# Logits beside the second normalisation, the token scatter on a queue of its own, and the first two stages merged, in a two-layer S4D and mixture-of-experts block

## The chip, the cores and the metric

The kernel runs on one core of a Trainium2 chip. The core has five instruction streams: PE (TensorE, matmuls and transposes), DVE (VectorE), ACT (ScalarE), POOL (GpSimd) and SP (SyncE, which here only issues DMAs). The metric is the device time of one execution in microseconds (us); lower is better. The profile covers one execution; its span runs from the first instruction to the last.

## The reference

A block of two layers over T = 4096 tokens of width 256, in float32. Each layer normalises its input, computes a sequence part `s` and a gate `g`, and adds `s * g`.

```python
x = L0_attn_x                                   # (1, 4096, 256)
xn = _layernorm(x)
s = _L0_attn_ref(xn, log_A_real, A_imag, C_re, C_im, log_dt, D, ln_w, ln_b)  # S4D: long convolution, 64 states a channel; skip; layernorm
g = _silu(xn @ weight.T + pooled(xn) @ disha)   # pooled: sums over groups of 64 columns
x = x + s * g
xn = _layernorm(x)
s = _L1_attn_ref(xn, Wqkv, Wo, conv_w)          # "ripple" attention: 8 heads, 13 offsets (0, 1, 2, ... 2048),
                                                #  a 7-tap convolution of v, and a linear attention; times Wo
g = _silu(_L1_ffn_ref(xn, Wg, W1, W2, W3, Ws1, Ws2, Ws3))
x = x + s * g
```

The second gate is a mixture of experts:

```python
scores = softmax(xf @ Wg)                       # 32 experts
weights, indices = top_k(scores, 4)             # 16384 (token, choice) pairs
for e in range(32):                             # at most CAP = 2048 pairs each, in order of the tokens
    out = swiglu(xf[tok], W1[e], W2[e], W3[e]) * w
    y = y.at[tok].add(out)
return y + swiglu(xf, Ws1, Ws2, Ws3)            # the shared expert
```

## The kernel before

Every engine has a stream written by hand; semaphores order the streams, and a stage ends when all five have come to its end, so that the first instruction of a stage waits for the slowest stream of the one before. Tokens are held as 32 blocks of 128 (`NC`, `NJ`). The stages, in order:

- `stage_norm_gate0` (L120): SP loads `X` in quarters. DVE takes the statistics of all 32 blocks, and then normalises each block twice: once into a double buffer `xf`, which PE transposes (L240), and once into `XN`, which is kept. ACT copies each transpose, PE multiplies it with the gate's weights `weff` (L249), and ACT writes silu of the product into `G0` (L215).
- `stage_s4d_constants` (L274): from the S4D parameters, a chain of 128x128 operations of DVE (`tt` L344, `ts` L347), for which ACT computes exp, tanh and the sines. POOL builds the power tables `EAA` and `EAB` beside it.
- `stage_s4d_states`, `stage_scan_and_outputs`: states, scan and outputs of the long convolution.
- `stage_mix0` (L836): layernorm of the outputs, times `G0`, plus `X`; then the second normalisation, in eight groups of four blocks: DVE and ACT normalise, PE transposes (L925), and DVE (L966) and ACT copy the transposes into `XT`, whose columns are kept in another order than they come (strided copies).
- `stage_projections_and_routing` (L991): PE computes the logits for 512 tokens a turn (L1120), ACT copies them to SBUF, PE turns them by 32 transposes (L1126). Loop 1 over 32 blocks: q and v (L1147). Beside it DVE does the softmax, the four best (`max`, `max_index`), and the slot of each pair: one-hot rows, a count along the tokens in log steps, and PE's two matmuls that add up over the 128 partitions. PE does these after block `COUNT_AFTER` of loop 1. Loop 2 over 32 blocks (L1192 on): k, the shared expert, the linear attention's sums, and the convolution's taps on DVE. It begins when DVE has set `settled`, after the list of experts `EXP` (L1360). POOL copies `V` (L1100) in loop 1, and then scatters the tokens' rows to their slots in DRAM: 4 indirect DMAs a block, for `SENT_EARLY = 27` blocks (L1106). SP loads those rows, waits until older ones are sent (L1070), and issues the stores of the shared expert's result `z` (L1072) and of the convolution (L1076).
- `stage_experts_and_attention` (L1432): POOL builds the shift matrices `SH` and the mask, and scatters the last five blocks (L1707); the rest of POOL's work is adding up (L1723). Eight heads of attention, 13 offsets each: PE shifts K and V (L1614), DVE multiplies. Between these, at steps that are worked out in Python, lie 80 "gates" on PE, each of which is the work of two tiles of 128 slots of the experts. `elapsed(t)` is the planner's due time of step t, and `START` the due time at which the first gate is set:

```python
START, END = 52.0, elapsed(STEPS * NH - 1)
def gates_after(t):
    return min(NGR, max(0, 1 + int((elapsed(t) - START) * NGR / (END - START)))) if elapsed(t) >= START else 0
```

- `stage_mix1` (L1799): gathers the experts' results (128 indirect DMAs of POOL) and adds everything up.

Of the kernel before, what the change touches and what calls it, by code (L numbers as in the profile page):

```python
# [15 lines left out]
P = 128  # L16
T, D = 4096, 256
NC = T // P
NST = 64
# [25 lines left out]
SENT_EARLY = 27  # L45
CLEARS = SLOTS // 1024
# [73 lines left out]
def stage_norm_gate0(nc, x, weight, disha, ident, XN, G0, zero, xs_dram):  # L120

    KD = D // P
    with Core(nc) as k:
# [9 lines left out]
        xf = [k.sb(f"a_xf{b}", [P, D]) for b in range(2)]  # L133
        xT = [k.sb(f"a_xT{b}", [P, KD, P]) for b in range(2)]
        tp = [k.ps(f"a_tp{b}", [P, KD, P]) for b in range(2)]
        gp = [k.ps(f"a_gp{b}", [P, D]) for b in range(2)]
        wt = k.ps("a_wt", [P, KD, D])
        x_in = [k.sem(f"a_x_in{i}") for i in range(4)]
        w_in = k.sem("a_w_in")
        pool_link, dve_link = k.sem("a_pool"), k.sem("a_dve")  # L140
        ident_ready = k.sem("a_ident_ready")
        wt_ready, weff_ready = k.sem("a_wt_ready"), k.sem("a_weff_ready")
        var_ready, std_ready = k.sem("a_var_ready"), k.sem("a_std_ready")
        xf_ready = k.sem("a_xf_ready")
        tp_ready, xT_ready = k.sem("a_tp_ready"), k.sem("a_xT_ready")
        gp_ready, g_ready = k.sem("a_gp_ready"), k.sem("a_g_ready")
        with nc.Block() as block:

            @block.sync
            def _(sp):  # L150
                for i in range(4):
                    c0 = i * NC // 4
                    sp.dma_start(X[:, c0:c0 + NC // 4, :],
                                 x[0, c0 * P:(c0 + NC // 4) * P, :].rearrange("(c s) d -> s c d", s=P)
                                 ).then_inc(x_in[i], 16)
                sp.wait_ge(zeroed, 1)
                clear_slots(sp, xs_dram, zero, cleared, 0, 9)
                sp.wait_ge(cleared, 16 * 9)

            @block.gpsimd  # L160
            def _(pool):
                link = Chain(pool, pool_link)
                pool.memset(zero[:], 0.0).then_inc(zeroed, 1)
                make_identity(pool, link, ident[:])
                pool.sem_inc(ident_ready, 1)

            @block.vector
            def _(ve):
                link = Chain(ve, dve_link)
                for i in range(4):  # L170
                    ve.wait_ge(x_in[i], 16)
                    for c in range(i * NC // 4, (i + 1) * NC // 4):
                        ve.bn_stats(stats[:, c, :], X[:, c, :])
# [27 lines left out]
            def _(act):  # L201
# [15 lines left out]
                for b in range(2):  # L217
                    move(b, b)
# [1897 lines left out]
```

## Time and profile before

| | us |
|---|---|
| median of 3 runs | 1507.49 (1504.95 to 1509.70) |
| the profiled execution | 1501.68 |
| its span | 1499.6 |
| busy: DVE, PE, POOL, ACT | 1153.3, 1063.0, 618.4, 480.4 |

No engine is busy for the whole span: DVE 77%, PE 71%. Because the stages follow one another, the page's shares of busy time are means over parts with different limits; each stage is to be read by itself, by what its last stream waited for. The times in the rows are us from the start of the span.

### The profile page before, as it was taken

The page shows a single profiled execution, that of the slowest core. Times are in us where ns is not written, and L with a number is a line of the kernel's source. Part 1 is how long each engine was busy: PE and PEld are TensorE (multiplying, and loading weights), DVE is VectorE, ACT ScalarE, POOL GpSimd, SP SyncE. Part 2 cuts the span into 40 slices and gives each one's busy share as a digit, 9 for nine tenths or more (in the row PEclk, how much of TensorE's full clock was granted, in tenths as well). Part 3 has the DMA queues.
Part 4 walks back from the last instruction along what each step waited for, and adds up shares of the span by engine and source line. Part 5 has one row for each costly group of instructions (what it writes and reads, how often), then busy time and mean ns, then how long its engine had stood idle before and what let it go on. Part 6 is the DMA issues. An engine that isn't in the chain of part 4 may idle for free. (4 is left out here: it accounts for less than half of the span.)

```text
span 1499.6 us, 23737 instructions
## 1 busy us (share of the span) xinstructions
PE 1063.0 (71%) x7440; PEld 801.0 (53%) x7440; DVE 1153.3 (77%) x2080; ACT 480.4 (32%) x975; POOL 618.4 (41%) x480
## 2 busy tenths in 40 slices
PE   3605656455602995999757998989999998667776
PEld 3504545344402484888613666666666766455554
DVE  5587998873578199788768978788988879658776
ACT  2517667110044342233201323223323232233332
POOL 0010000004920035777565270707254361777775
PEclk9858787656856998999979999999999999979988
DMA  9105652899515001454323867677776867367675
GB/s 341 42 24 205 220 203 87 229 292 363 168 62 192 29 1 36 156 174 162 142 98 105 246 191 219 201 223 212 226 236 197 244 200 214 102 207 231 207 215 158
DMA packets 244965, 264.69 MB, mean 177 GB/s; under 512 B 22016, under 2 KB 229248, under 8 KB 242816
## 3 DMA queue, kind: packets, MB, share of 16 engines
q1 hardware_dynamic: 201568, 199.66, 42.8%
q0 software_dynamic: 12288, 33.57, 7.0%
q10 hardware_dynamic: 31008, 30.15, 6.1%
q8 instruction: 59, 0.97, 0.3%
q14 instruction: 42, 0.34, 0.1%
HBM read 166.57 MB, written 96.73 MB: 176 GB/s over the span
## 5 line engine op out<-in xcount | busy, mean ns | idle before, releaser
L1723 POOL TENSOR_TENSOR j_acc<-j_acc,j_pr 128x1024 f32<-128x1024 f32 x80 | 190.5, 2381 | 11.8 <-POOL j_acc L1723 0.4
L1589 PEld LDWEIGHTS j_hp<-j_xT,j_wa 128*128 128x128 f32 x1280 | 156.2, 193 | 9.5 <-issue 4.8
L1589 PE MATMUL j_hp<-j_xT,j_wa 128*128 128x128 f32 x1280 | 156.7, 276 | 0.9 <-ACT j_xT L1650 0.9
L1879 POOL DMA_INDIRECT m_gt<-slots_out,GIDX x128 | 135.7, 1060 | 41.4 <-issue 38.7
L1106 POOL DMA_INDIRECT slots_in<-g_xr,SIDX x108 | 125.1, 1158 | 38.3 <-issue 31.4
L1614 PE MATMUL j_slot<-K,j_sh 128*128 128x512 f32 x224 | 118.5, 646 | 22.0 <-DVE j_prod L1756 12.2
L1723 POOL TENSOR_TENSOR j_acc<-j_pr 128x1024 f32<-128x1024 f32 x8 | 18.8, 2353 | 278.0 <-DVEq L1795 278.0
L1764 DVE TENSOR_REDUCE j_sc<-j_prod 128x32 f32<-128x1024 f32 x104 | 127.7, 1228 | 3.6
L1614 PE MATMUL j_slot<-V,j_sh 128*128 128x512 f32 x224 | 114.2, 628 | 21.4 <-DVE j_pr L1787 17.2
L592 PE MATMUL c_vtp<-ident,c_v 128*128 128x128 f32 x256 | 44.7, 347 | 105.1 <-DVE c_v L519 105.1
L1663 ACT COPY j_ob<-j_op 128x512 f32<-128x512 f32 x80 | 46.9, 586 | 179.0 <-PE j_op L1601 179.0
L1756 DVE TENSOR_TENSOR j_prod<-Q,j_slot 128x512 f32<-128x512 f32 x112 | 72.7, 683 | 35.5 <-PE j_slot L1614 22.1
L1601 PE MATMUL j_op<-j_wb,j_gate 128*128 128x256 f32 x320 | 87.5, 397 | 14.9 <-DVE j_gate L1735 12.6
L592 PEld LDWEIGHTS c_vtp<-ident,c_v 128*128 128x128 f32 x256 | 39.1, 180 | 108.8 <-DVE c_v L519 108.8
L783 POOL TENSOR_TENSOR XN<-XN,e_d 128x512 f32<-128x512 f32 x16 | 20.3, 1269 | 183.3 <-PE e_ytp L737 183.3
L1976 DVE SCALAR_TENSOR_TENSOR m_z<-m_gt,WK,m_z 128x256 f32<-128x256 f32 x128 | 61.6, 481 | 37.4 <-DMA m_gt<-slots_out,GIDX 37.4
L1601 PEld LDWEIGHTS j_op<-j_wb,j_gate 128*128 128x128 f32 x320 | 58.8, 196 | 58.8 <-DVE j_gate L1735 34.1
L1787 DVE TENSOR_TENSOR j_pr<-j_slot,j_far 128x512 f32<-128x512 f32 x112 | 73.6, 687 | 20.0 <-PE j_slot L1614 13.1
L1200 PE MATMUL g_bank<-XT,WS 128*128 128x128 f32 x512 | 66.4, 284 | 19.5 <-DVE g_th L1389 19.5
L1650 ACT COPY j_xT<-j_tp 128x512 f32<-128x512 f32 x80 | 46.9, 586 | 97.4 <-PE j_tp L1575 90.4
L1200 PEld LDWEIGHTS g_bank<-XT,WS 128*128 128x128 f32 x512 | 62.0, 196 | 29.1 <-DVE g_th L1389 28.6
L1614 PEld LDWEIGHTS j_slot<-K,j_sh 128*128 128x128 f32 x224 | 41.1, 206 | 62.1 <-issue 29.6
(305 smaller groups left out, 2475.9 us busy)
## 6 DMA issues: line engine op xcount, KB each, us to landing
j_wa<-in_L_ffn_W_dram SPq DMA_DIRECT2D x320, 128.0 KB, 2.3
slots_in<-zero SPq DMA_DIRECT2D x20, 1024.0 KB, 6.7
j_xs<-slots_in SPq DMA_DIRECT2D x80, 256.0 KB, 3.4
j_wb<-in_L_ffn_W_dram SPq DMA_DIRECT2D x160, 128.0 KB, 2.7
slots_out<-j_ob ACTq DMA_DIRECT2D x80, 256.0 KB, 3.1
v_powers<-c_v SPq DMA_DIRECT2D x16, 1024.0 KB, 4.0
e_table<-padded_taps SPq DMA_DIRECT2D x32, 512.0 KB, 7.2
e_table<-v_powers SPq DMA_DIRECT2D x32, 512.0 KB, 6.8
```

The lines of the kernel that those rows point to most:

```text
L592: last = pe.transpose(vtp[:, m // 4, m % 4, :], V[g % 2][:, m // GH, m % GH, :], ident[:])
L1106: pool.indirect_dma_start(xs_dram, bass.IndirectOffsetOnAxis(SIDX[:, j, n:n + 1], 0), xr[j % RING][:], None, bounds_check=SLOTS - 1, oob_i ...
L1200: last = pe.matmul(hp[b][:, s, m, :], w[:, d, m * P:(m + 1) * P], XT[:, d, j, :], start=(d == 0), stop=(d == KD - 1))
L1589: last = pe.matmul(hp[b][:, i, own], WA[b][:, t, i, d, :], xT[b][:, d, own], start=(d == 0), stop=(d == KD - 1))
L1601: last = pe.matmul(op[:, t, :], gate[b][:, t * P:(t + 1) * P], WB[r][:, t, :], start=True, stop=True)
L1614: pe.matmul(slot[n % NSLOT][:], SH[:, SHIFTS.index(1 << i), :], src[:, h, columns(hf), :], start=True, stop=True).then_inc(moved, 1)
L1723: pool.tensor_tensor(dst, first[:], PR[n % NPR][:], ALU.add).then_inc(folded, 1)
L1756: ve.tensor_tensor(prod[:, columns(hf), :], q[:, columns(hf), :], slot[n % NSLOT][:], ALU.mult).then_inc(taken, 1)
L1764: link(ve.tensor_reduce(SC[:, s, :], prod[:], AX_X, ALU.add))
L1787: ve.tensor_tensor(dst[:, columns(hf), :], slot[n % NSLOT][:], w[:, columns(hf), :], ALU.mult).then_inc(taken, 1)
L1879: pool.indirect_dma_start(gt[b][:, n, :], None, o_dram, bass.IndirectOffsetOnAxis(GIDX[:, j, n:n + 1], 0)).then_inc(got[b], 16)
L1976: return ve.scalar_tensor_tensor(z[:], gt[j % RING][:, n, :], WK[:, j, n:n + 1], z[:], ALU.mult, ALU.add)
```

## The change

The two first stages become one, `stage_norm_gate0_and_constants`. SP loads the S4D parameters ahead of `X`. Each block is normalised once, into `XN`, and PE transposes that; statistics, moments, square root and normalisation go by quarters of eight blocks. The constants' first 14 operations of DVE stand ahead of the statistics, and the rest behind the fourth quarter. Both pairs of sines are asked for together. ACT keeps the gate's product by a copy, and the silu of `G0` is taken at the start of the scan stage.

```diff
+                statistics(0)
+                for q in range(QUARTERS):
+                    own = slice(q * QC, (q + 1) * QC)
+                    moments_to_scale(ve, link, stats[:, own, :], mean[:, own], rstd[:, own], tmp[:, own])
+                    ve.sem_inc(var_ready, 1)
...
+                        normalise(0)
+                    if q + 1 < QUARTERS:
+                        statistics(q + 1)
+                    if q:
+                        normalise(q)
...
+                ve.wait_ge(act_done, 7)
                 ts(v["t1"], v["em"], -1.0, 1.0, mul, add)
...
+                for c in range(NC):
+                    if c + 2 < NC:
+                        if (c + 2) % QC == 0:
+                            deviation((c + 2) // QC)
+                        act.wait_ge(gp_ready, c + 1)
+                        move(c + 2)
+                    keep_gate(c)
...
+                act.preload_act_table(ACT.Silu)
+                for i in range(XPARTS):
+                    part = G0[:, i * NC // XPARTS:(i + 1) * NC // XPARTS, :]
+                    act.activation(part, part, ACT.Silu).then_inc(gated, 1)
```

The logits move into `stage_mix0`, one group of four blocks behind the transposes; DVE copies them to `LT`.

```diff
+                    for d in range(D // P):
+                        last = pe.matmul(lgt[i % 2][:], WG[:, d, :], XT[:, d, :, block_columns(i)],
+                                         start=(d == 0), stop=(d == D // P - 1))
+                    last.then_inc(lgt_ready, 1)
...
+                    if i:
+                        logits(i - 1)
+                logits(NBK - 1)
+                pe.wait_ge(lgt_taken, NBK)
+                for j in range(NJ):
+                    last = pe.transpose(LG[j // (NJ // 2)][:, j % (NJ // 2) * NE:(j % (NJ // 2) + 1) * NE], LT[:, j, :],
+                                        ident[0:NE, 0:NE])
```

In the projections' stage the routing works on the logits themselves, with the four choices in one operation of 4096 elements a partition, strided adds, and a scan along the tokens; the softmax follows behind `routed`. ACT copies `V`, POOL builds `SH` (now one 128x192 tile) and the mask, and all 128 scatter DMAs stand here. SP only loads rows; the stores of `z` and of the convolution are issued on ACT.

```diff
-    COUNT_AFTER = 21
+    COUNT_AFTER = 10
+    EXP_AFTER = 20
...
+                tt(OH, over_choices(ie[:].unsqueeze(1).to_broadcast([P, NJ, NE])),
+                   IF[:, :, 0:TOPK].rearrange("p j n -> p n j").unsqueeze(3).to_broadcast([P, TOPK, NJ, NE]), ALU.is_equal)
+                a3 = by_expert(A).rearrange("p e j -> p j e")
+                tt(a3, OH[:, 0, :, :], OH[:, 1, :, :], ALU.add)
+                for n in range(2, TOPK):
+                    tt(a3, a3, OH[:, n, :, :], ALU.add)
+
+                link(ve.tensor_tensor_scan(B, FRESH, A, 0.0, ALU.mult, ALU.add))
...
+                tt(OH, OH, over_choices(SL), ALU.mult)
+                link(ve.tensor_reduce(POS[:].rearrange("p j n -> p n j"), OH, AX_X, ALU.add))
                 link(ve.tensor_copy(SIDX[:], POS[:]))
                 ve.sem_inc(routed, 1)
...
+                    if j >= 3:
+                        send_z(j - 3)
                     if j >= 2:
                         store_z(j - 2)
+                    if j % PER_CONV == 1 and j > PER_CONV:
+                        send_conv(j // PER_CONV - 1)
```

In the experts' stage the scatter, the building of `SH` and the mask, and the waits for them are gone, and the gates are spread from an earlier step.

```diff
-    START, END = 52.0, elapsed(STEPS * NH - 1)
+    START, END = 17.0, elapsed(STEPS * NH - 1)
...
-                pe.wait_ge(movable, 1)
...
-                ve.wait_ge(masked, 1)
```

On DVE, at the program's start, the order before was: statistics of all blocks, then two normalisations a block, and the constants in a stage of their own (`a_` names are the gate's, `b_` names the constants').

```order
L173 BN_STATS a_stats<-a_x 128x6 x32
...
L179 RECIPROCAL a_rstd<-a_rstd 128x32
L183 TENSOR_TENSOR a_weff<-a_wt,a_drep 128x256 x2
L186 TENSOR_SCALAR a_xf<-a_x,a_mean,a_rstd 128x256
L188 TENSOR_SCALAR XN<-a_x,a_mean,a_rstd 128x256
...
L349 MEMSET b_hpi 128x128
L351 COPY b_ai<-b_tp 128x128
```

The same place of the changed kernel, from the last statistics to the constants' main part:

```order
L308 BN_STATS a_stats<-a_x 128x6 x8
L314 RECIPROCAL a_rstd<-a_rstd 128x8
L316 TENSOR_SCALAR XN<-a_x,a_mean,a_rstd 128x256 x8
...
L314 RECIPROCAL a_rstd<-a_rstd 128x8
L316 TENSOR_SCALAR XN<-a_x,a_mean,a_rstd 128x256 x8
L288 TENSOR_SCALAR b_t<-b_em 128x128
L337 RECIPROCAL b_t<-b_t 128x128
```

The constants' main part has moved directly behind the last quarter's normalisation, and no stage's end lies between.

On PE, at the end of `stage_mix0` and the start of the next stage, the order before was this (`f_tp` are the transposes, `WG` the router's weights, the two branches the stage's end):

```order
L925 MATMUL f_tp<-ident,X 128x128 x64
L869 UNCONDITIONAL_BRANCH
L1112 UNCONDITIONAL_BRANCH
L1120 MATMUL g_bank<-XT,WG 32x512 x4
L1126 MATMUL g_bank<-ident,K 128x32 x4
L1120 MATMUL g_bank<-XT,WG 32x512 x2
...
L1126 MATMUL g_bank<-ident,K 128x32 x8
L1147 MATMUL g_bank<-WQKV,XT 128x256 x8
```

In the changed kernel:

```order
L914 MATMUL f_tp<-ident,X 128x128 x16
L900 MATMUL f_lgt<-XT,WG 32x512 x2
L914 MATMUL f_tp<-ident,X 128x128 x8
...
L900 MATMUL f_lgt<-XT,WG 32x512 x4
L922 MATMUL LG<-ident,f_lt 128x32 x32
L846 UNCONDITIONAL_BRANCH
L1110 UNCONDITIONAL_BRANCH
L1129 MATMUL g_bank<-WQKV,XT 128x256 x8
```

The logits' matmuls have moved in between the transposes, and the next stage begins with loop 1.

On POOL, from the copies of `V` to the first head's adding up, the order before was:

```order
L1100 COPY V<-g_fk 128x8x32 x32
L1106 DMA slots_in<-g_xr,SIDX 20480x256 x108
L1058 UNCONDITIONAL_BRANCH
L1688 UNCONDITIONAL_BRANCH
L1691 MEMSET j_sh 128x896
L1694 AFFINE_SELECT j_sh<-j_sh 128x128 x7
L1697 MEMSET j_mask 128x416
L1700 AFFINE_SELECT j_mask<-j_mask 128x32 x13
L1707 DMA slots_in<-j_ob,SIDX 20480x256 x20
L1723 TENSOR_TENSOR j_acc<-j_pr 128x1024
```

In the changed kernel:

```order
L1090 MEMSET SH 128x192
L1092 AFFINE_SELECT SH<-SH 128x192
L1094 MEMSET MASK 128x416
L1097 AFFINE_SELECT MASK<-MASK 128x32 x13
L1104 DMA slots_in<-g_xr,SIDX 20480x256 x128
L1060 UNCONDITIONAL_BRANCH
L1666 UNCONDITIONAL_BRANCH
L1677 TENSOR_TENSOR j_acc<-j_pr 128x1024
```

The shifts, the mask and twenty scatters have moved ahead of the stage's end, and the copies of `V` have left POOL.

## Rows read from the trace of the kernel before

**Rows 1.** Stretches: each engine's busy us (instructions), clock, DMA share, GB/s.

```profile
490.80:752.40 261.60, 221.97 (x1288) 183.03 (x1288) 195.52 (x397) 84.17 (x236) 145.16 (x147) 0.95 0.29 101
752.40:1315.10 562.70, 479.31 (x2368) 331.79 (x2368) 463.52 (x640) 155.10 (x280) 260.00 (x138) 0.95 0.64 193
```

**Rows 2.** Timeline of DVE, first stage: start, us, operation, [idle before <-releaser].

```profile
8.48 2.71 DVE L173 BATCH_NORM_STATS2 a_stats<-a_x 128x6 f32<-128x256 f32 x8 [8.48 <-DMA a_x<-in_L_attn_x_dram]
...
14.70 5.55 DVE L173 BATCH_NORM_STATS2 a_stats<-a_x 128x6 f32<-128x256 f32 x16 [0.30 <-DMA a_x<-in_L_attn_x_dram]
...
22.66 0.76 DVE L183 TENSOR_TENSOR a_weff<-a_wt,a_drep 128x256 f32<-128x256 f32 x2
```

**Rows 3.** Timeline of ACT, first stage: the last two gates.

```profile
60.75 0.38 ACT L215 ACTIVATE G<-a_gp 128x256 f32<-128x256 f32 x1 [0.21 <-PE a_gp L249]
61.83 0.38 ACT L215 ACTIVATE G<-a_gp 128x256 f32<-128x256 f32 x1 [0.69 <-PE a_gp L249]
```

**Rows 4.** Timeline of DVE, second stage (the constants).

```profile
72.46 0.23 DVE L347 TENSOR_SCALAR b_t<-b_em 128x128 f32<-128x128 f32 x1
...
79.77 0.23 DVE L347 TENSOR_SCALAR b_dp<-b_em 128x128 f32<-128x128 f32 x1 [1.06 <-ACT b_xr L336]
...
98.31 0.28 DVE L347 TENSOR_SCALAR CM<-b_cti 64x128 f32<-64x128 f32 x1
```

**Rows 5.** Timeline of ACT, scan stage: its first operation.

```profile
283.10 0.58 ACT L721 COPY e_yt<-e_ytp 128x512 f32<-128x512 f32 x1 [14.92 <-PE e_ytp L737]
```

**Rows 6.** Timelines of PE and DVE: end of `stage_mix0`, logits, loop 1's start.

```profile
472.62 1.97 PE L925 MATMUL f_tp<-ident,X 128*128 128x128 f32 x8 [53.89 <-DVE X L961]
...
486.47 1.34 PE L925 MATMUL f_tp<-ident,X 128*128 128x128 f32 x8 [0.51 <-DVE XT L966]
487.14 1.03 DVE L966 COPY XT<-f_tp 128x512 f32<-128x512 f32 x1 [0.81 <-PE f_tp L925]
490.82 6.58 PE L1120 MATMUL g_bank<-XT,WG 128*32 128x512 f32 x8 [3.00 <-PEq L88]
...
497.69 1.90 PE L1120 MATMUL g_bank<-XT,WG 128*32 128x512 f32 x4
...
511.60 3.72 PE L1147 MATMUL g_bank<-WQKV,XT 128*128 128x256 f32 x16
```

**Rows 7.** Timeline of DVE: maxima, last index, end of the routing, loop 2's first operation.

```profile
526.01 3.07 DVE L1299 MAX8 K<-K 128x8 f32<-128x32 f32 x32
...
534.22 0.18 DVE L1302 FIND_INDEX8 h_i<-K 128x8 uint32<-128x32 f32 x1
...
579.84 0.23 DVE L1348 CAST SIDX<-h_pos 128x128 uint32<-128x128 f32 x1
...
581.39 5.49 DVE L1274 TENSOR_TENSOR K<-h_sb,h_ig 128x5120 f32<-128x5120 f32 x1
...
593.81 0.48 DVE L1405 TENSOR_SCALAR g_low<-K 128x256 f32<-128x256 f32 x1 [0.57 <-ACT K L1256]
```

**Rows 8.** POOL's scatter (timeline; page, part 5), and SP's issues and waits.

```profile
582.56 5.20 POOL L1106 DMA_INDIRECT slots_in<-g_xr,SIDX  x1 [0.30 <-issue]
L1106 POOL DMA_INDIRECT slots_in<-g_xr,SIDX x108 | 125.1, 1158 | 38.3 <-issue 31.4
L1072 SPq DMA_DIRECT2D shared_out<-g_zs x32: 332/333/502, 607.1 to 748.8; - x32
SPq L1070 <- DMA slots_in<-g_xr,SIDX: 150.5, 14, 98.7
```

**Rows 9.** Timelines of DVE and POOL, experts' stage: first operation; three heads.

```profile
761.63 1.28 DVE L1756 TENSOR_TENSOR j_prod<-Q,j_slot 128x512 f32<-128x512 f32 x2 [12.02 <-POOLq L1702]
...
802.87 2.36 POOL L1723 TENSOR_TENSOR j_acc<-j_pr 128x1024 f32<-128x1024 f32 x1 [14.11 <-DVEq L1795]
867.05 2.35 POOL L1723 TENSOR_TENSOR j_acc<-j_pr 128x1024 f32<-128x1024 f32 x1 [32.27 <-DVEq L1795]
...
1283.41 2.35 POOL L1723 TENSOR_TENSOR j_acc<-j_pr 128x1024 f32<-128x1024 f32 x1 [40.55 <-DVEq L1795]
```

More of the change, by code:

```diff
@@ L44 @@
 FAR = 1.0e30
[L45 to L46 removed]
+CLEARS, CLEARS_FIRST = SLOTS // 1024, 7
 class Chain:
@@ new lines, in _, with transposes, products @@
+            @block.tensor
+            def _(pe):
+                pe.wait_ge(ident_ready, 1)
+                pe.wait_ge(raw_in, 64)
+                for i in range(4):
+                    last = pe.transpose(btp[:, i, :], raw[i][:].rearrange("p g n -> p (g n)"), ident[:])
+                last.then_inc(btp_ready, 1)
+                pe.wait_ge(w_in, 48)
+                for j in range(KD):
+                    for d in range(KD):
+                        last = pe.transpose(wt[:, d, j * P:(j + 1) * P], wraw[:, j, d * P:(d + 1) * P], ident[:])
+                last.then_inc(wt_ready, 1)
+                def transposes(c):
+                    pe.wait_ge(xn_ready, c + 1)
+                    for d in range(KD):
+                        last = pe.transpose(tp[c % 2][:, d, :], XN[:, c, d * P:(d + 1) * P], ident[:])
+                    last.then_inc(tp_ready, 1)
+                def products(c):
+                    pe.wait_ge(xT_ready, c + 1)
+                    if c >= 2:
+                        pe.wait_ge(g_ready, c - 1)
+                    for d in range(KD):
+                        last = pe.matmul(gp[c % 2][:], xT[c % 2][:, d, :], weff[:, d, :],
+                                         start=(d == 0), stop=(d == KD - 1))
+                    last.then_inc(gp_ready, 1)
+                transposes(0)
+                transposes(1)
+                pe.wait_ge(weff_ready, KD)
+                for c in range(NC):
+                    products(c)
+                    if c + 2 < NC:
+                        transposes(c + 2)
@@ L366, in _ @@
                 link(ve.scalar_tensor_tensor(v["em"], v["em"], 2.0, v["t1"], mul, mul))
+                ts(DP[:, 0, :], v["em"], 1.0, None, add)
+                for i in range(6):
+                    tt(DP[:, i + 1, :], DP[:, i, :], DP[:, i, :], mul)
+                ve.sem_inc(powers_ready, 1)
+                tt(v["mag"], DP[:, 6, :], DP[:, 6, :], mul)
                 tt(v["t1"], v["e1"], v["e1"], mul)
@@ L1217, in _ @@
                 act.preload_act_table(ACT.Exp)
-                for i in range(TURNS):
-                    act.wait_ge(lgt_ready, i + 1)
-                    act.copy(LT[:, JB * P * i:JB * P * (i + 1)], lgt[i % 2]).then_inc(lgt_taken, 1)
                 def keep_turned(j):
@@ L1342, in _ @@
-                tt(SL[:], SL[:], a[:], ALU.add)
-                tt(SL[:], SL[:], over_j(d[:]), ALU.add)
-                for n in range(TOPK):
-                    tt(OH[:], over_j(ie[:]), over_e(IF[:, :, n]), ALU.is_equal)
-                    tt(PR[:], OH[:], SL[:], ALU.mult)
-                    link(ve.tensor_reduce(POS[:, :, n], PR[:], AX_X, ALU.add))
+                link(ve.tensor_tensor_scan(ends[:], ones[:, 0:NE], ng[:], 0.0, ALU.mult, ALU.add))
+                tt(sa[:], ends[:], ng[:], ALU.subtract)
```

506 lines of the change are left out of this document (200 added, 306 removed).

## The prediction, made before the changed kernel was run

> **What bounds the kernel now.** I read the page first, then the stretches of the two long stages, then the timelines around each stage's end, because a stage begins only when the slowest stream of the one before has come to its end. The reader is to see in each which engine comes last. In the first stage DVE hands over the first block at 23.4 (22.66 + 0.76) [rows 2], and gates leave ACT every 1.08 us until 62.2 [rows 3]. In the second it is DVE's chain of small operations, whose main part starts at 72.46 and which ends at 98.6 [rows 4]. `stage_mix0` ends with transposes and copies; the logits then stand alone, from 490.8 to 511.6 [rows 6]. The projections' stage is nearly full of PE (222.0 of 261.6 us) [rows 1], but loop 2 does not wait for PE: it waits for the last result of the routing on DVE [rows 7]. The experts' stage is bound by DVE and PE together (463.5 and 479.3 of 562.7 us) [rows 1].
>
> **The first two stages.** The DMAs of the parameters stand ahead of `X`, six more issues at 0.33 to 0.5 us each [rows 8], some 2.5; with their own transfer I let the first quarter land at 11.7 and not at 8.48. Statistics of a quarter take 2.7 [rows 2], to 14.4. The seven small operations, square root and reciprocal took 22.66 - (14.70 + 5.55) = 2.4, and `weff` 0.76 [rows 2], so the first normalised block can start at about 17.6, not 23.4: `X` need not be whole. The chain then keeps its pace: 62.2 - 23.4 = 38.8 for 32 blocks of 1.08 leaves 4.2 of start [rows 2, 3]. ACT takes the fourth square root behind the gate of block 21: 17.6 + 4.2 + 23 x 1.08 = 46.6. DVE then needs a reciprocal and eight normalisations, at most 0.4 each, since it made two a block in less than 1.08 [rows 3]: 50. Now the constants' main part: from 72.46 to 77.9 (79.77 less the wait of 1.06 and less three operations of 0.2 to 0.3 that now stand in front) and from 79.77 to 98.6 [rows 4], 5.4 + 18.8 = 24.2. It ends at 74. PE and ACT end the gates at about 58, beneath it. **-24.5**, bounds -20 (`X` lands 4 later) and -28 (it lands as before). The silu of `G0` costs nothing: ACT stands idle for 14.9 us before its first operation of the scan stage at 283.1; 512 elements take 0.58 there, so four activations of 2048 take 9.3 and end within a us of that [rows 5]; without the idle time it would be those 9.3.
>
> **The logits beside the second normalisation.** PE had 1.34 us of transposes a group, and gets two matmuls (four instructions) a group more, 1.90 [rows 6]. 3.24 exceeds the pace that the copies set now, (486.47 - 472.62) / 7 = 1.98, so PE becomes the bound: 472.62 + 4.1 (two groups at the pace of the start) + 6 x 1.34 + 8 x 1.90 = 500, and 0.4 for the last copies. DVE's copy, at the strided copy's 1.03, and 32 transposes at 0.09 (511.60 - 497.69 holds seven turns' matmuls, 1.90 each, with 28 transposes beneath and between) give about 504; with the 2 us that lie between the last copy and the next stage's first operation, loop 1 begins at 506 instead of 511.6 [rows 6]. Bounds 503 (the copies hide more) and 511 (strided reading of `XT` slows the matmuls). The gain is 5.6 and not the 20.8 that vanish behind the gap, because the work is moved, not removed. Behind the gap the first logits ran at 6.58 for eight instructions where later ones took 1.90 for four, 2.8 more [rows 6]; that start now falls on loop 1, so I add 3 there.
>
> **The routing and loop 2.** Two blocks' products took 3.72 [rows 6]; with the turning of v I put a block at 1.95, and loop 1 at 63.4. Loop 2's first operation came at 593.8, behind the list of experts, which stands behind `routed` (580.1) and operations of 5.49 [rows 7]. Now, from 506: maxima and indices as before, 534.4 - 526.0 [rows 7], 8.4; a cast 0.5; a comparison of 4096 elements, 5.49 x 4096 / 5120 = 4.4 [rows 7]; three additions with strided output, between 1.1 (the same row over five) and 2.1 (twice the strided copy of 512 elements [rows 6]), taken at 2.0, 6.0; the scan, which no row shows, between 1.1 (one pass) and four times that, taken at 2.6; a subtraction and the count 2.5; small ones 1.6; two strided additions and a combination 5.5; product and sum of 4096 elements 8.8; a cast. Together 41, bounds 34 and 50: `routed` at 547. Softmax and list follow, 593.8 - 580.1 = 13.7 [rows 7], and end at 561, before loop 1 does (506 + 63.4 + 3 = 572.4). So loop 2 begins at 575 with its preparation, 18.8 earlier. The copies of `V` on ACT cost nothing: about 0.4 us a block on an engine busy for 84.2 of 261.6 [rows 1]; uncovered, 32 x 0.4 = 13.
>
> Loop 2 and the stage's end took 752.4 - 593.8 = 158.6 [rows 1, 7]. SP waited 150.5 us for scattered rows, with the stores of `z` queued behind [rows 8]; on ACT they no longer wait for a scatter, which I put at -6.5. Against it, ACT issues 40 DMAs at 0.33 to 0.5 [rows 8]: 17 us, of which I take 7 as seen, since ACT waits for PE between. So 159, an end at 734, and 1 for the last stores. The scatter: 108 took 125.1 + 38.3 less some 5.7 of first wait, 1.46 each [rows 8]; 547 + 128 x 1.46 = 734, with landing and the stage's end 737. Both come together; I take the end at 737 instead of 752.4. **-15.4**, the logits' share included; bounds -3 and -22.
>
> **The experts' stage.** DVE's first operation came 9.2 after the stage's start [rows 1, 9], behind shifts and mask; without them 1.5. **-7.7**, bounds -7 and -8.5. The gates: the first head took 867.05 - 802.87 = 64.2 from adding up to adding up, the mean of the next six is (1283.41 - 867.05) / 6 = 69.4 [rows 9]. Due from 52, the gates come at 11.4 a head, and half as many in that first interval: 5.2 / 5.7 = 0.9 us a gate. Due from 17, they come at 10.45 a head: 0.95 x 0.9 x 7 heads = -6, and -2 at the tail; the seven new gates of head 0 lie in PE's idle time at the stage's start. **-8**; bounds -24 (a gate costs all its work on PE, which I estimate at 3.5 from PE's 479.3 us) and +5 (head 0 pays for them).
>
> **The sum.** -24.5 - 15.4 - 7.7 - 8 = -55.6, so a span of 1444 and a profiled time of 1446 (1501.68 - 55.6). The lowest of the three runs lies 3.3 above the profiled execution and the median 5.8; I add 3: **1449**. The forecast's own range is 1436 to 1461. About 0.3% (4.5 us) is what a measurement of this kernel can tell from no change.
>
> **The rivals.** *(A) The heads are bound by PE.* Then a gate less a head saves 3.5 and not 0.9, -24 instead of -8: 1433. For it: PE is busy for 479 of 562 us [rows 1]; against it, the 0.9 a gate [rows 9].
> *(B) The new routing is slow.* PE waits for its count at block 10 (506 + 3 + 10 x 1.95 = 529), and ACT at block 20 for the shifted logits (548), so each us by which the chain is later than my 41 goes into loop 1. At the bound of 50: 1449 + 10 = 1459. For it: strided copies cost double [rows 6]. Against it: loop 1's end had 11 us to spare in the sum above.
> *(C) The stores' other queue buys nothing.* The issues lie on loop 2's path in full, 17 instead of 7: 1459; for it speaks that ACT's exponentials and tanhs are steps that DVE and PE wait for. Against it speaks SP's wait of 150.5 [rows 8]. The Trainium skill ("DMA: Bandwidth & Descriptors", section "Issuing engines are not separate DMA queues") says that all DMAs run on the same 16 engines whoever issues them, and that a second issuer saves only the time of issuing; by that rule the stores gain nothing. The trace of before leaves it open: it shows SP waiting with stores behind the wait, and not what the late stores then cost.
> *(D) Slower: the scatter beside loop 2.* All 128 scatters now lie beside the loops, and the stage ends with them. At 2.2 us each, it ends at 547 + 282 + 3 = 832: 1449 + 95 = 1544. It decides the sign above (737 + 55 - 3 - 547) / 128 = 1.89 each. For it: one issue took 5.20 [rows 8]. Against it: the mean over 108 beside the same loop is 1.46. The Trainium skill ("SBUF — State Buffer", section "Who interferes with whom") would have that issue undisturbed, as it infers that `tensor_tensor` leaves the writing of descriptors alone; this trace differs: the 5.20 (582.56 to 587.76) lies over one (581.39 to 586.88).
> *(E) Nothing comes of it:* the merged stage waits quarter by quarter, and loop 2's end eats the rest; within 0.3% of 1507. No row speaks for it.
>
> **How the numbers follow.** Forecast 0.55, A 0.15, B 0.12, C 0.11, D 0.05, E 0.02. The likeliest gives 1449. The range holds forecast, A, B and C but for their far ends: 1422 to 1474. Faster by over 0.3%: the first four, 0.93; within it: 0.02; slower: 0.05.
>
> **What would show it.** Right: DVE's first normalisation near 17.6 and the states' stage starting near 75; PE without gaps in the logits, and loop 1 starting 5 us earlier than now beyond the shift of the first stages; no wait of PE or ACT for the routing in loop 1; loop 2 directly behind loop 1; the scatter's mean at 1.4 to 1.5 and its end within a few us of loop 2's; head periods near 68.5. Wrong: a gap on PE before the count, ACT's DMA issues ahead of late tanhs, or scatters of 1.9 us and more.

## The result: 3.7% faster

| | before | changed |
|---|---|---|
| median | 1506.22 us (4 runs, 1504.92 to 1509.70) | 1450.62 us (4 runs, 1449.74 to 1451.55) |
| the profiled execution, its span | 1501.68, 1499.6 | 1451.28, 1449.5 |

The ratio is 0.9627, with a 95% interval of 0.9608 to 0.9647. The forecast was 1449 us, in a range of 1422 to 1474. By stage, from each stage's first instruction to the next one's in the two traces:

| | before | changed | difference | forecast |
|---|---|---|---|---|
| first two stages (merged) | 99.3 | 75.4 | -23.8 | -24.5 |
| states, scan | 323.4 | 325.7 | +2.3 | 0 |
| `stage_mix0` | 68.1 | 80.7 | +12.6 | the two together |
| projections and routing | 261.6 | 228.0 | -33.6 | -15.4 |
| experts and attention | 562.7 | 551.5 | -11.2 | -15.7 |
| last stage | 184.5 | 188.2 | +3.7 | 0 |

The spans differ by -50.1. The forecast's was -55.6.

### The profile after

DVE's timeline in the merged stage (start, duration, operation, and in brackets the idle time before it and what ended it):

```profile
17.43 2.67 DVE L316 TENSOR_SCALAR XN<-a_x,a_mean,a_rstd 128x256 f32<-128x256 f32 x8
...
29.17 0.20 DVE L314 RECIPROCAL a_rstd<-a_rstd 128x8 f32<-128x8 f32 x1 [2.11 <-ACT a_rstd L221]
...
38.90 0.20 DVE L314 RECIPROCAL a_rstd<-a_rstd 128x8 f32<-128x8 f32 x1 [2.64 <-ACT a_rstd L221]
...
48.62 0.20 DVE L314 RECIPROCAL a_rstd<-a_rstd 128x8 f32<-128x8 f32 x1 [5.50 <-ACT a_rstd L221]
...
74.46 0.28 DVE L288 TENSOR_SCALAR CM<-b_cti 64x128 f32<-64x128 f32 x1
```

The first block is normalised at 17.4 instead of 23.4 [rows 2], and the constants' last operation ends at 74.7 instead of 98.6 [rows 4]. Three times DVE stands idle until ACT has taken a square root, 10.2 us in all: the root waits in ACT's stream behind blocks whose pace PE sets, though its input was written 4.7 us and more earlier.

PE's timeline at the end of `stage_mix0`, and where loop 1 begins:

```profile
469.77 1.09 PE L914 MATMUL f_tp<-ident,X 128*128 128x128 f32 x8
470.79 1.90 PE L900 MATMUL f_lgt<-XT,WG 128*32 128x512 f32 x4
472.63 1.09 PE L914 MATMUL f_tp<-ident,X 128*128 128x128 f32 x8
473.65 3.62 PE L900 MATMUL f_lgt<-XT,WG 128*32 128x512 f32 x8
478.04 2.17 PE L922 MATMUL LG<-ident,f_lt 32*128 32x32 f32 x32 [0.77 <-DVE f_lt L944]
481.83 5.14 PE L1129 MATMUL g_bank<-WQKV,XT 128*128 128x256 f32 x16 [1.62 <-PEq L87]
```

PE has no gap there any more and sets the pace, 2.86 us a group, where the copies set 1.98 before [rows 6]. Loop 1's first two blocks take 5.14 and not 3.72: the clock's slow start has moved onto them. The granted clock over these 5.14 us was 0.71; before, it was 0.54 over the first logits (490.82 to 497.40) and 1.00 over loop 1's first two blocks.

DVE's timeline of the routing and of loop 2's first and last operations, and POOL's of the scatter:

```profile
495.59 6.28 DVE L1273 TENSOR_TENSOR K<-K 128x1024 f32<-128x1024 f32 x3
501.90 2.29 DVE L1305 TENSOR_TENSOR_SCAN K<-K 128x1024 f32<-128x1024 f32 x1
...
521.17 0.23 DVE L1329 CAST SIDX<-K 128x128 uint32<-128x128 f32 x1
...
524.38 5.49 DVE L1273 TENSOR_TENSOR K<-h_ends,g_th 128x5120 f32<-128x5120 f32 x1
...
549.55 0.45 DVE L1399 TENSOR_SCALAR g_low<-K 128x256 f32<-128x256 f32 x1 [11.08 <-ACT K L1244]
...
698.88 0.15 DVE L1422 COPY KVB<-g_bank 32x1 f32<-32x1 f32 x1
```

```profile
522.46 1.16 POOL L1104 DMA_INDIRECT slots_in<-g_xr,SIDX  x1 [31.96 <-issue]
...
525.26 5.46 POOL L1104 DMA_INDIRECT slots_in<-g_xr,SIDX  x1 [0.30 <-issue]
...
704.86 0.97 POOL L1104 DMA_INDIRECT slots_in<-g_xr,SIDX  x1 [0.31 <-issue]
```

DVE has finished the routing 11 us before loop 2 begins, where loop 2 had waited for it [rows 7]. Loop 2 takes 149.5 us on DVE (549.55 to 699.03), and 155.8 before (593.81 to 749.61). The scatter takes 183.4 us (522.46 to 705.83), 1.43 an issue, and now outlasts loop 2 by 6.8: it is POOL that ends this stage, and the next begins at 709.80.

The experts' stage, DVE's first operation and POOL's first adding up of heads 0, 1 and 7:

```profile
711.93 0.69 DVE L1709 TENSOR_TENSOR j_prod<-Q,j_slot 128x512 f32<-128x512 f32 x1 [12.90 <-PE j_slot L1593]
```

```profile
757.31 2.35 POOL L1677 TENSOR_TENSOR j_acc<-j_pr 128x1024 f32<-128x1024 f32 x1 [51.47 <-DVEq L1748]
...
827.21 2.35 POOL L1677 TENSOR_TENSOR j_acc<-j_pr 128x1024 f32<-128x1024 f32 x1 [37.61 <-DVEq L1748]
...
1231.24 2.35 POOL L1677 TENSOR_TENSOR j_acc<-j_pr 128x1024 f32<-128x1024 f32 x1 [35.80 <-DVEq L1748]
```

A head's first adding up serves as its mark. DVE starts 2.1 us into the stage and not 9.2, but head 0 comes to its mark only 2.9 earlier (47.5 after the stage's start, 50.4 before), since it now holds gates. The first whole period, from mark to mark, is 69.9 and not 64.2, the mean of the next six 67.3 and not 69.4 [rows 9].

### The profile page after: what moved, and what is told of

Same layout as the page of the kernel before. It is cut to its first block and busy times, and to the rows that moved or that the text cites. A ratio compares the mean times of both kernels' runs of the same rounds, so it can differ in the third digit from the quotient of the medians.

```text
span 1449.5 us, 23390 instructions
## 1 busy us (share of the span) xinstructions
PE 1060.1 (73%) x7440; PEld 801.9 (55%) x7440; DVE 1135.2 (78%) x2046; ACT 497.7 (34%) x1009; POOL 598.6 (41%) x444
## 5 line engine op out<-in xcount | busy, mean ns | idle before, releaser
L1104 POOL DMA_INDIRECT slots_in<-g_xr,SIDX x128 | 144.7, 1130 | 70.7 <-issue 68.9
L1832 POOL DMA_INDIRECT m_gt<-slots_out,GIDX x128 | 138.6, 1083 | 39.7 <-issue 38.7
L1593 PE MATMUL j_slot<-V,SH 128*128 128x512 f32 x224 | 117.0, 642 | 23.5 <-DVE j_pr L1740 21.9
L1593 PE MATMUL j_slot<-K,SH 128*128 128x512 f32 x224 | 110.7, 612 | 17.9 <-PEq L1060 12.0
L1580 PE MATMUL j_op<-j_wb,j_gate 128*128 128x256 f32 x320 | 91.8, 412 | 27.4 <-DVE j_gate L1689 25.8
L1740 DVE TENSOR_TENSOR j_pr<-j_slot,j_far 128x512 f32<-128x512 f32 x112 | 73.4, 686 | 23.4 <-PE j_slot L1593 17.0
L1182 PE MATMUL LG<-XT,WS 128*128 128x128 f32 x512 | 64.7, 280 | 15.0 <-DVE g_th L1383 15.0
L1593 PEld LDWEIGHTS j_slot<-V,SH 128*128 128x128 f32 x224 | 40.8, 202 | 62.9 <-DVE j_pr L1740 37.4
L1182 PEld LDWEIGHTS LG<-XT,WS 128*128 128x128 f32 x512 | 60.3, 192 | 24.7 <-DVE g_th L1383 24.3
```

Of the source, the lines that this page charges most:

```text
L1104: pool.indirect_dma_start(xs_dram, bass.IndirectOffsetOnAxis(SIDX[:, j, n:n + 1], 0), xr[j % RING][:], None, bounds_check=SLOTS - 1, oob_i ...
L1182: last = pe.matmul(hp[b][:, s, m, :], w[:, d, m * P:(m + 1) * P], XT[:, d, j, :], start=(d == 0), stop=(d == KD - 1))
L1580: last = pe.matmul(op[:, t, :], gate[b][:, t * P:(t + 1) * P], WB[r][:, t, :], start=True, stop=True)
L1593: pe.matmul(slot[n % NSLOT][:], SH[:, SHIFTS[0] - (1 << i):SHIFTS[0] - (1 << i) + P], src[:, h, columns(hf), :], start=True, stop=True).th ...
L1740: ve.tensor_tensor(dst[:, columns(hf), :], slot[n % NSLOT][:], w[:, columns(hf), :], ALU.mult).then_inc(taken, 1)
L1832: pool.indirect_dma_start(gt[b][:, n, :], None, o_dram, bass.IndirectOffsetOnAxis(GIDX[:, j, n:n + 1], 0)).then_inc(got[b], 16)
```

## The experiments

Each is the changed kernel with one edit; times are medians with their ratio to the kernel before, timed beside it. The changed kernel is the base: 1450.62, and 1450.95 (ratio 0.9617, 0.9579 to 0.9655) in the last experiment, where it ran again unaltered. Its two traces begin the experts' stage at 709.80 and at 707.49, so a boundary moves by up to 2.3 us from one execution to the next; where that matters, the length of the stage is given for both.

### The gates due from 52 again

```diff
-    START, END = 17.0, elapsed(STEPS * NH - 1)
+    START, END = 52.0, elapsed(STEPS * NH - 1)
```

> The changed kernel with the gates due from 52 again (START 52.0 instead of 17.0), nothing else. By the prediction's term (0.9 us a gate, seven later gates a head): 8 us slower than the changed kernel, about 1458. By the head periods of the changed kernel's trace (head 0 and the first full head got longer by 4.2 and 5.7, the next six shorter by 2.06 each, the tail by 1.6): 4 us slower, about 1454. Rival A (heads bound by PE): 24 slower, 1474. If the gates' work is the same wherever it lies: no change, 1450.

Measured: 1458.03 us, ratio 0.9673 (0.9639 to 0.9707), 7.4 slower than the changed kernel. As a sum that is nearer to the prediction's 8 than to the 4 of the head periods, and neither nothing nor rival A's 24. POOL's timeline of heads 0, 1 and 7:

```profile
752.97 2.35 POOL L1677 TENSOR_TENSOR j_acc<-j_pr 128x1024 f32<-128x1024 f32 x1 [48.43 <-DVEq L1748]
...
817.43 2.36 POOL L1677 TENSOR_TENSOR j_acc<-j_pr 128x1024 f32<-128x1024 f32 x1 [32.27 <-DVEq L1748]
...
1238.87 2.35 POOL L1677 TENSOR_TENSOR j_acc<-j_pr 128x1024 f32<-128x1024 f32 x1 [38.93 <-DVEq L1748]
```

With the gates where they were, head 0 comes to its mark 44.5 after the stage's start (708.49), so 5.9 of the 7.1 us of the vanished waits show there. But from there to the mark of head 7 it took 485.9 and not 480.5 as in the kernel before, at the same number of gates. Over these stretches PE was busy 441.1 us and not 434.8, at a granted clock of 0.95 to 0.97 and not 0.98:

```profile
867.00:1283.00 416.00, 379.23 (x1993) 275.31 (x1992) 351.11 (x488) 131.20 (x238) 174.90 (x72) 0.98 0.72 216
```

```profile
817.00:1239.00 422.00, 384.84 (x1995) 276.37 (x1993) 353.52 (x490) 131.12 (x238) 174.64 (x73) 0.97 0.70 213
```

(The first is a stretch of the kernel before, the second of this one; the columns are those of [rows 1].) So most of what the vanished waits gave was lost again, at a lower clock: the stage took 560.4 and not 562.7 as before. Whether that is the change's doing or differs from one execution to the next stays open: it is one execution of each.

What a gate costs can be read beside it. By the planner's steps head 0 gets 1 gate from 52 and 7 from 17, head 1 gets 11 either way, and heads 2 to 7 lose one each. The six periods from the mark of head 1 to that of head 7 took 421.4 us here, 416.4 before and 404.0 in the changed kernel (403.2 to 406.1 in all ten traces with gates from 17): for six gates 12.4 us less than before, at the same granted clock of 0.98, and 17.4 less than here, so 2 to 3 each. The other end pays: head 0's mark came 3.0 later in the changed kernel than here and the first period was 5.4 longer, while the tail behind the last mark stayed at 30.0. 17.4 less 8.5 is the stage's 8.9. The first row is that first period in the kernel before, the second the six periods in the changed kernel:

```profile
803.00:867.00 64.00, 55.52 (x270) 37.01 (x270) 56.78 (x78) 17.24 (x31) 30.19 (x12) 0.98 0.64 193
```

```profile
827.00:1231.00 404.00, 365.17 (x1849) 257.50 (x1848) 350.36 (x484) 120.92 (x219) 174.83 (x72) 0.98 0.67 205
```

### More of the clears in the first stage

```diff
-CLEARS, CLEARS_FIRST = SLOTS // 1024, 7
+CLEARS, CLEARS_FIRST = SLOTS // 1024, 14
```

> The changed kernel with 14 of the 20 clears in the first stage and 6 among the states, instead of 7 and 13. The states' stage grew from 172.3 to 174.2 us with two clears more. If the clears are its cause (0.9 each), seven fewer give 6 us back: 1444 to 1445, with the states' stage at 168. If not: no change. If 14 clears outlast the constants (1 MB each behind 4 MB of input), the first stage ends later than 75 and the kernel is slower.

Measured: 1450.67 us, ratio 0.9626 (0.9592 to 0.9660): no change. The states' stage took 174.7 us with six clears left to it and 174.2 with thirteen. The clears are not why it grew by 1.8 (172.3 before); my theory fell, and that cause stays open.

### The stores on SP again

```diff
+                for j in range(NJ):
+                    if j + RING < NJ:
+                        sp.wait_ge(sent[j % RING], 16 * TOPK * (j // RING + 1))
+                        sp.dma_start(xr[j % RING][:], token_rows(xn1_dram, j + RING)).then_inc(row_in[j % RING], 16)
+                    sp.wait_ge(zs_ready, j + 1)
+                    sp.dma_start(token_rows(z_dram, j), zs[j % 2][:]).then_inc(z_stored[j % 2], 16)
...
-                    if j >= 3:
-                        send_z(j - 3)
```

> The changed kernel with the stores of z and of the convolution issued on SP again, behind SP's waits for the scattered rows. The prediction: the stores on SP cost loop 2 6.5 us, the issues on ACT 7, so loop 2 keeps its length of 149.5 (549.6 to 699.0) within a few us. Since the scatter ends the stage 7 us after loop 2 in the changed kernel, the time should stay within 2 us either way: 1449 to 1453. Rival C (issues on ACT lie on loop 2's path, nothing gained by the queue): loop 2 gets shorter, to 140 or less, and the time stays, since the scatter ends the stage. If the queue of its own matters more: loop 2 grows to 156 or more and the kernel gets slower.

Measured: 1464.18 us, ratio 0.9722 (0.9688 to 0.9757), 13.6 slower. I had expected at most 2. POOL's last scatter and DVE's last operation of loop 2, and what SP waited for:

```profile
717.37 0.97 POOL L1116 DMA_INDIRECT slots_in<-g_xr,SIDX  x1 [0.30 <-issue]
```

```profile
705.54 0.15 DVE L1414 COPY KVB<-g_bank 32x1 f32<-32x1 f32 x1
```

```profile
SPq L1072 <- DMA slots_in<-g_xr,SIDX: 111.1, 16, 50.1
...
SPq L1074 <- ACT g_zs L1241: 83.5, 19, 29.2
```

Loop 2 took 155.3 (550.36 to 705.69), as before the change, and 5.8 more than with the stores on ACT. That is what is left of the stores' gain when the issues are paid; rival C, by which loop 2 should have got shorter here, is refuted. ACT waited 12.6 us in all until an earlier store of `z` had landed, and never for that in the changed kernel:

```profile
ACT g_zs L1241 <- DMA shared_out<-g_zs: 12.6, 7, 3.5
```

What the issues cost ACT does not show: from a block's tanh to the next copy of `K` it takes 0.80 us with the issue between (619.96 to 620.76 in the changed kernel) and without it (622.46 to 623.26 here). And the scatter ended 12.5 later. SP's stream is in order, so a store that waits 29 us for `z` holds back the rows of a later block, just as the rows' wait holds back the stores. In this trace POOL waited 16.2 us for rows (1.8 in the changed kernel's), 15.0 of it at one place: the rows' load is issued only behind the first store of `z`, and POOL's next scatter follows when they are there.

```profile
563.28 0.35 SPq L1074 DMA_DIRECT2D shared_out<-g_zs  x1
563.67 0.43 SPq L1072 DMA_DIRECT2D g_xr<-xn  x1
```

```profile
567.74 0.97 POOL L1116 DMA_INDIRECT slots_in<-g_xr,SIDX  x1 [14.96 <-DMA g_xr<-xn]
```

The queue of its own freed both sides. The Trainium skill ("DMA: Bandwidth & Descriptors", section "Issuing engines are not separate DMA queues") says that a second issuer saves only the time of issuing, as the transfers share the same engines; 40 issues of 0.33 to 0.5 us [rows 8] are some 17 us in SP's stream, but SP stood waiting for 194.6 us in this trace (111.1 and 83.5): what this run shows to matter are the waits in one issuer's stream, which hold up what is issued behind them.

### Two of the 32 blocks scattered in the experts' stage

```diff
+SENT_EARLY = 30
...
+                for b in late:
+                    sp.dma_start(xr[b], token_rows(xn1_dram, SENT_EARLY + b)).then_inc(row_in[b], 16)
+                sp.wait_ge(scattered, 16 * TOPK * (NJ - SENT_EARLY))
                 load_tokens(0, 0, True)
```

> The changed kernel with the last two of the 32 blocks scattered at the start of the experts' stage again (8 of 128 indirect DMAs), nothing else. Theory: POOL's scatter, not loop 2, now sets the end of the projections' stage (705.8 against 699.0); eight issues less end it at about 695.6, so loop 2 sets the end, and the stage ends 6 to 7 us earlier; the experts' first tokens come some 13 us into the next stage, about when the first gate is due: 1443 to 1446. Rival: what is gained is given back, since PE waits for the first gate's tokens in head 0: 1449 to 1452.

Measured: 1450.84 us, ratio 0.9629 (0.9595 to 0.9663): no change. SP's timeline in the experts' stage, and PE's:

```profile
702.73 0.80 SPq L1537 DMA_DIRECT2D j_ob<-xn  x2
717.36 0.89 SPq L1516 DMA_DIRECT2D j_xs<-slots_in  x2
```

```profile
720.10 1.13 PE L1564 MATMUL j_tp<-ident,j_xs 128*128 128x128 f32 x4 [10.62 <-DMA j_xs<-slots_in]
```

The theory was right in its first half: the stage took 222.9 us and not 228.0 (226.7 in the second trace of the changed kernel) and ended 7.1 earlier (702.73 and not 709.80; the other 2 stood ahead of it), so POOL did end it. The rival was right in the second: the first tokens are loaded 7.6 later, PE stands 10.6 us in front of the first gate, and the shifts queued behind that gate wait with it. The experts' stage took 558.2 and not 551.5 (553.3 in the second trace).

### Pieces of the constants in DVE's waits

```diff
+                def piece(q):
+                    if q == 1:
+                        ve.wait_ge(act_done, 7)
+                        ts(v["t1"], v["em"], -1.0, 1.0, mul, add)
...
                     if q:
+                        piece(q)
                         normalise(q)
```

> The changed kernel with three pieces of the constants (1.5, 2.0 and 4.7 us) moved from behind the fourth quarter into DVE's waits for the second, third and fourth square root (2.1, 2.6 and 5.5 us in the trace of the changed kernel). Theory: the merged stage ends with DVE, whose waits for the roots are idle, and PE and ACT end their blocks 15 us earlier: 8 us faster, 1442 to 1443, the states' stage starting at 67 instead of 75.4. Rival: the pieces push the normalisations back, or POOL's tables, now beside the normalisations, slow these down: a gain below 4.

Measured: 1445.97 us, ratio 0.9598 (0.9557 to 0.9640), 4.7 faster than the changed kernel. The stage's last operation, and the next stage's first:

```profile
65.63 0.28 DVE L288 TENSOR_SCALAR CM<-b_cti 64x128 f32<-64x128 f32 x1
66.60 0.48 DVE L460 MEMSET c_ktp<- 128x512 f32 x1 [0.69 <-PEq L163]
```

The stage is 8.8 shorter (7.7 against the second trace of the changed kernel, where the states begin at 74.25), as the theory has it: the waits were real, and idle. In the profiled execution the later stages took some back (the states' 176.7 and not 174.2, the experts' 556.8 and not 551.5), with nothing in them changed. The last version below has the same edit, and there they took nothing back (172.7 and 552.1); so the 4.7 is not shown to be all that the edit is worth.

### The logits at the head of the projections' stage again

```diff
-                    if i:
-                        logits(i - 1)
...
+                for i in range(TURNS + 1):
+                    if i < TURNS:
...
+                        for d in range(KD):
+                            last = pe.matmul(lgt[i % 2], WG[:, d, :], XT[:, d, JB * i:JB * i + JB, :],
+                                             start=(d == 0), stop=(d == KD - 1))
```

> The changed kernel with the logits at the head of the projections' stage again (matmuls, ACT's copies and transposes as in the kernel before), nothing else. Theory: the second normalisation gets 12.6 us shorter, as it was, the logits stand alone for 20.8, and loop 1 and the routing start 7 to 8 us later; POOL's scatter, which ends the stage, starts as much later: 1457 to 1459. Rival 1: the logits were hidden beside the normalisation, and 20 us come back: 1471. Rival 2: the move was worth nothing, as 12.6 us of it were given to PE's new bound and the rest to the half clock at loop 1's start: 1450 to 1452.

Measured: 1459.69 us, ratio 0.9676 (0.9628 to 0.9723), 9.1 slower. PE's timeline:

```profile
471.33 5.05 PE L1092 MATMUL g_bank<-XT,WG 128*32 128x512 f32 x8 [2.97 <-PEq L87]
...
490.58 3.72 PE L1119 MATMUL g_bank<-WQKV,XT 128*128 128x256 f32 x16
```

Loop 1 starts at 490.6 and not 481.8, and the experts' stage at 718.5 and not 709.8: the 8.8 go through to the end of that stage. From the start of `stage_mix0` to loop 1 it took 88.6 us, against 80.7 and 79.6 in the two traces of the changed kernel and 88.9 before; the six runs lie between 1448.58 and 1464.51, so the 9.1 alone would tell less. So the move was worth 8 to 9 us, not 20 and not nothing. It exchanges 20 us alone for 12.6 of PE's new bound.

### The comparison of 5120 elements in four

```diff
-                tt(G1[:], ends[:].unsqueeze(1).to_broadcast([P, NTL, NE]), ig[:].unsqueeze(2).to_broadcast([P, NTL, NE]),
-                   ALU.is_le)
+                for n in range(4):
+                    own = slice(n * NTL // 4, (n + 1) * NTL // 4)
+                    tt(G1[:, own, :], ends[:].unsqueeze(1).to_broadcast([P, NTL // 4, NE]),
+                       ig[:, own].unsqueeze(2).to_broadcast([P, NTL // 4, NE]), ALU.is_le)
```

> The changed kernel with the comparison of 5120 elements a partition, which two inputs from SBUF feed, cut into four of 1280; nothing else. One scatter took 5.46 us beside it in the changed kernel, where others take 0.97. If a DVE instruction of this kind holds the descriptor writing off for as long as it lasts, no scatter exceeds 2.4 us there, three or four go through in its time, and since the scatter ends the stage the kernel gains 2 to 4 us: 1447 to 1449. If it was something else (the sum over 5120, or a stall of the queue), one scatter still takes about 5 us and the time stays.

Measured: 1443.28 us, ratio 0.9586 (0.9544 to 0.9629), 7.3 faster than the changed kernel. POOL and DVE at the place:

```profile
523.98 1.47 POOL L1104 DMA_INDIRECT slots_in<-g_xr,SIDX  x1 [0.30 <-issue]
525.76 1.22 POOL L1104 DMA_INDIRECT slots_in<-g_xr,SIDX  x1 [0.30 <-issue]
527.28 1.22 POOL L1104 DMA_INDIRECT slots_in<-g_xr,SIDX  x1 [0.30 <-issue]
528.81 1.22 POOL L1104 DMA_INDIRECT slots_in<-g_xr,SIDX  x1 [0.30 <-issue]
```

```profile
523.11 6.07 DVE L1273 TENSOR_TENSOR K<-h_ends,g_th 128x1280 f32<-128x1280 f32 x4
```

Four issues of 1.2 to 1.5 us stand where one of 5.46 stood, and none of the 128 exceeds 1.91. All else of the kernel is the same, so it was this one DVE instruction, with both inputs in SBUF, that held the issue up for as long as it lasted; the sum over the same 5120 elements, which reads one input, did not (issues beside it took 0.97). The Trainium skill ("SBUF — State Buffer", section "Who interferes with whom") infers that `tensor_tensor` leaves the writing of descriptors alone; in these two traces the issue as a whole was held, and the measurement decides. The same section says that with both inputs in SBUF `tensor_tensor` contends with GpSimd's reads; an indirect DMA also reads its row numbers from `SIDX` in SBUF, and no run here tells whether its reading or its writing was held. The scatter ends at 700.3, level with loop 2, and the next stage starts at 705.25, 4.6 earlier. Of this, 1.8 stood already at loop 1's start; the stage itself took 225.2 and not 228.0 (226.7 in the second trace), 1.5 to 2.8 less, where 2 to 4 were expected. The rest of the 7.3 is not in a place that I can name, and lies within what the runs differ by (1438.78 to 1448.26).

### The copies of `V` on POOL again

```diff
+                for j in range(NJ):
+                    pool.wait_ge(vs_ready, j + 1)
+                    pool.tensor_copy(V[:, :, j, :], by_head(vs[j % 2][:])).then_inc(v_taken, 1)
...
-                    act.copy(V[:, :, j, :], by_head(qvp[b][:, D:2 * D])).then_inc(v_taken, 1)
```

> The changed kernel with the copies of V (32, one a block of loop 1) on POOL again, ahead of the scatter in its stream; nothing else. Theory: POOL then comes to the scatter only when loop 1 ends (about 547) instead of at 522, and the scatter sets the stage's end: 20 to 25 us slower, 1470 to 1475. By the prediction's term (the copies cost nothing on either engine): 1450.

Measured: 1473.13 us, ratio 0.9787 (0.9745 to 0.9830), 22.5 slower. POOL's last copy, first and last scatter:

```profile
549.84 0.40 POOL L1102 COPY V<-g_fk 128x256 f32<-128x256 f32 x1 [1.55 <-ACT g_fk L1216]
550.81 1.18 POOL L1108 DMA_INDIRECT slots_in<-g_xr,SIDX  x1 [0.57 <-issue]
...
728.52 0.98 POOL L1108 DMA_INDIRECT slots_in<-g_xr,SIDX  x1 [0.30 <-issue]
```

The slots are known at 524.0, but POOL comes to the scatter at 550.8, behind copies of 0.4 us that wait for loop 1. That is 68.6 us after loop 1's start, as it was before the change (69.5): without the copies' move the earlier routing would not have let the scatter, which ends the stage, begin any earlier.

### Both edits that paid, and the changed kernel again

The pieces in the waits and the comparison in four, together:

> The changed kernel with both edits that paid: pieces of the constants in DVE's waits for the roots, and the comparison of 5120 elements in four. They act on different stages, so their gains should add: 4.7 and 7.3 by the medians measured apart, 1438 to 1440. If the first one's 8.8 us (start of the states' stage in its trace) come through in full: 1434 to 1436. If loop 2, which the split scatter no longer outlasts, or the later stages take part of it back: 1441 to 1444.

> The changed kernel itself, unaltered, on the same chip and beside the same runs as the version with both edits, so that the sizes found on this chip have their own base: 1450 to 1452.

Measured, side by side: 1442.81 us (ratio 0.9571, 0.9534 to 0.9607) and 1450.95 us (0.9617, 0.9579 to 0.9655). The version with both is 8.1 faster than the changed kernel and by median level with the version of the split comparison alone, 1443.28. The medians do not add to 12, but the six runs of each version lie some 8 us apart (1438.83 to 1446.72 and 1446.43 to 1453.99), so this does not show that the edits get in each other's way. In the two traces of these runs the gain does come through: the states begin at 66.33 and not 74.25, the experts' stage at 695.88 and not 707.49, the experts' and the last stage keep their lengths (552.1 and 553.3, 189.1 and 189.4), and the spans are 1437.1 and 1450.2. But the first of the two is the fastest of its six runs; the others have no trace, and what kept them slower stays open.

## Why the prediction came out, point by point

The time lies within 2 us of the forecast, but partly because misses cancel. The profiled execution was forecast at 1446 and took 1451.3; I had added 3 for the distance of the runs from it, and here the runs lie no higher than the profiled one. That the two medians differ by 55.6, the very figure of the sum, is luck: the profiled execution before lay 4.5 below its median, the one after 0.7 above.

**The merged stage: right (-24.5, measured -23.8).** `X` need not be whole: first normalisation at 17.4, forecast 17.6. The fourth root came later than forecast (48.4 and not 46.6), since I had not priced DVE's waits for the second and third: at each, a block on ACT takes 2.03 us where the pace is 1.10. The constants took 23.3 and not 24.2.

**The logits: mechanism right, size off.** PE became the bound and the work was moved, not removed. Loop 1 came 8.2 earlier than without the move (481.83 against 511.60, less 21.6 that the stages ahead gave), forecast 5.6; a group takes 2.86 and not 3.24. The 1.34 that I took for a group's transposes held a gap between its two halves; in a row they take 1.09, at a granted clock of 1.00 in both kernels. Loop 1's slow start cost 1.4 (5.14 less 3.72), forecast 3. Undone alone, the whole is worth 9.1 by the medians.

**The routing: right.** The slots were known 39.6 us after loop 1's start, forecast 41; strided additions 2.1 each, as bounded, the scan 2.29, taken at 2.6. Rival B is out: neither PE nor ACT waited for it.

**"The copies of `V` on ACT cost nothing": wrong as a statement of their worth.** They cost ACT nothing that shows (loop 2 begins 67.7 us after loop 1, and 70.5 with the copies on POOL), but I did not ask what stood behind them on POOL. There they would have held the scatter until loop 1's end: 22.5 us.

**The stores: the step that put -6.5 against +7 failed.** Loop 2 did get 6.3 shorter, but the 7 for ACT's issues does not show, and I had left out that the stores' waits on SP held the rows back too. Together the queue was worth 13.6 and not 0. With it the stage's end came 5.7 better than the forecast.

**The scatter: right in rate (1.43, forecast 1.46), and it ended the stage.** The forecast had it level with loop 2; it was 6.8 later. Rival D is out.

**The experts' stage: the gates right by luck, the start mis-sized.** The gates' shift measured 7.4, forecast 8, but both prices behind it were wrong. A gate less a head saved 2 to 3 us and not 0.9; I had taken the first period to hold half as many gates as the others, while PE ran 270 instructions in it and 332 (1993 / 6) in each of the next six. At 24 a gate (1993 less 1849, by six) their difference of 5.2 us is that of two to three gates and not of 5.7. And six gates moved to head 0, not seven, and were not free there: they cost 3.0 us up to its mark and 5.4 in the first period, where I had put nothing, and the tail gave nothing where I had put 2. Rival A is out as a sum (24), but its 3.5 a gate was nearer than my 0.9; it too had head 0 for nothing. The vanished waits were put at 7.7; 5.9 reached head 0's mark, and 2.3 the end of the stage in the trace with the gates due from 52.

**What the sum had not: +2.3 in the states and the scan, +3.7 in the last stage.** Of the first, 1.8 lie in the states' stage, and the clears are not their cause; the scan stage, which now holds the silu of `G0`, grew by 0.5, so that term, put at nothing, held to within that. The last stage's code is unaltered, and its length is not constant, as the next section but one shows.

## What to carry to other kernels

Price a moved piece of work by what is queued behind it in the stream it leaves, and not only by its cost where it goes: three small moves (`V` off POOL, the stores off SP, the logits into a slot where PE idled) were worth 22, 14 and 9 us, though none removed work. When a stage gets shorter, ask again which stream now ends it; here it became the scatter, and work pushed past the stage's end came straight back as a wait. Before a price is taken from a difference of two stretches, count in the trace what each holds; here a sum came out with two wrong prices in it. A long vector instruction with two inputs from SBUF can be worth cutting up where POOL issues indirect DMAs beside it.

## What the runs showed of the hardware beyond that

The last stage, whose code no experiment touched, took 188.2 us in the changed kernel's trace and 175.9 in that of the version with more clears; in the other ten traces it took 184.5 to 189.7. Both rows are stretches of the last stage:

```profile
1261.30:1449.50 188.20, 137.20 (x576) 101.29 (x576) 132.12 (x416) 58.73 (x161) 138.60 (x128) 0.86 0.67 203
```

```profile
1258.60:1434.50 175.90, 124.55 (x576) 90.53 (x576) 132.36 (x416) 58.80 (x161) 126.98 (x128) 0.95 0.73 217
```

At the same 128 gathers POOL is busy for 127.0 and not 138.6 us, and the granted clock is 0.95 and not 0.86. Why one execution falls into the faster rhythm was not tried; it is a reason to judge edits of a few us by the stage that they touch, and not by one execution's total.
